# Moving POOL's read of a chunk's states from the scan's end to the next chunk's product

**Profile.** How to read it: one execution, slowest core, us unless ns; L and a number is a source line. 1 busy time by engine, 2 the same in 40 slices (tenths; PEclk the granted TensorE clock), 3 DMA queues, 4 the chain that set the end, 5 groups by cost and what they waited for, 6 DMA issues and landing times.

```text
span 559.0 us, 6530 instructions
## 1 busy us (share of the span) xinstructions
PE 462.9 (83%) x2110; PEld 313.2 (56%) x2110; DVE 377.8 (68%) x663; ACT 392.9 (70%) x661; POOL 193.3 (35%) x188
## 2 busy tenths in 40 slices
PE   5586696579975987998969998999999899987865
PEld 4464573357654764765746664666666566652321
DVE  1326887799979999799998859999431185110820
ACT  3798856858898378698744998765897866854243
POOL 0160871495118971049692103642003000011001
PEclk9988787889999799899998998999999999997989
DMA  7636547132360311800140063000000000000000
GB/s 202 241 124 167 176 149 284 30 94 77 87 126 0 94 41 57 190 1 1 43 129 0 1 150 63 19 2 0 1 1 20 0 2 1 0 19 1 1 0 19
DMA packets 35473, 36.49 MB, mean 65 GB/s; under 512 B 12904, under 2 KB 30832, under 8 KB 35184
## 3 DMA queue, kind: packets, MB, share of 16 engines
q1 hardware_dynamic: 35152, 31.88, 21.6%
q10 hardware_dynamic: 288, 4.19, 1.9%
HBM read 31.61 MB, written 3.28 MB: 62 GB/s over the span
## 4 chain that ended last, share of the span: by engine, by line
PE 34%; DVE 23%; ACT 15%; POOL 11%; issue 9%; DMA 2%; SPq 2%; POOLq 0%; DVEq 0%; ACTq 0%
PE psF L751 8%; PE psS L769 8%; PE psB L708 4%; DVE XX L1809 3%; DVE norm L1806 3%; DVE U L1826 3%; DVE T L1824 3%; DVE T L1828 3%; ACT L1097 3%; ACT hid L1291 2%; ACT L1099 2%; PE psM L819 2%; PE psM L812 2%; POOL G L2165 2%; ACT hS L1140 2%
## 5 line engine op out<-in xcount | busy, mean ns | idle before, releaser
L769 PEld LDWEIGHTS psS<-we2s,hid 128*128 128x128 f32 x1024 | 136.7, 196 | 58.6 <-issue 45.3
L751 PE MATMUL psF<-h,we1s 128*128 128x512 f32 (+1 forms) x320 | 140.8, 531 | 14.9 <-ACT hid L1291 13.3
L769 PE MATMUL psS<-we2s,hid 128*128 128x128 f32 x1024 | 138.7, 280 | 8.7 <-ACT hid L1291 5.1
L1291 ACT ACTIVATE hid<-psF,col 128x512 f32<-128x512 f32 (+1 forms) x160 | 93.2, 598 | 53.3 <-PE psF L751 52.6
L2214 POOL TENSOR_TENSOR QS<-H,qn 128x512 f32<-128x512 f32 x32 | 46.9, 1481 | 95.2 <-DVE H L1834 86.0
L751 PEld LDWEIGHTS psF<-h,we1s 128*128 128x128 f32 x320 | 54.7, 198 | 42.4 <-ACT hid L1291 22.6
L1847 DVE SCALAR_TENSOR_TENSOR acc<-psS,gate,acc 128x128 f32<-128x128 f32 x128 | 36.3, 340 | 33.7 <-PE psS L769 33.7
L1834 DVE TENSOR_TENSOR_SCAN H<-A,T 128x576 f32<-128x576 f32 x32 | 56.0, 1751 | 1.1
L1099 ACT ACT_TABLE_LOAD x41 | 52.6, 1283 | 0.7
L1824 DVE TENSOR_TENSOR T<-wrep,H 128x648 f32<-128x648 f32 x32 | 33.7, 1052 | 13.7 <-DMA wrep<-XX 13.3
L708 PE MATMUL psB<-QS,worep 128*128 128x256 f32 x128 | 33.8, 424 | 7.5 <-POOL QS L2214 7.0
(11 more groups left out here) (195 smaller groups left out, 760.6 us busy)
## 6 DMA issues: line engine op xcount, KB each, us to landing
wrep<-scratch_dram SPq DMA_DIRECT2D x64, 144.0 KB, 3.5
krep<-scratch_dram SPq DMA_DIRECT2D x64, 128.0 KB, 3.0
hid<-fold_mats_dram SPq DMA_DIRECT2D x22, 256.0 KB, 4.1
we1s<-we_dram ACTq DMA_DIRECT2D x1, 2048.0 KB, 7.7
we2s<-we_dram ACTq DMA_DIRECT2D x1, 2048.0 KB, 12.2
wrep<-XX SPq DMA_DIRECT2D x8, 144.0 KB, 3.6
outT_dram<-x SPq DMA_DIRECT2D x4, 256.0 KB, 2.6
scratch_dram<-XX SPq DMA_DIRECT2D x3, 288.0 KB, 2.1
```

The costliest lines, as they stand in the source:

```text
L751: mm(bank[name][:, 0:ncols(w)], we1s[:, e, k * P:(k + 1) * P], h2[w % 2][:, 0:ncols(w)], start=True, stop=True).then_inc(s_hid_mm, 1)
L769: last = mm(bank[name][:, t * P:(t + 1) * P], hid[n % 2][:, k, t * P:(t + 1) * P], we2s[:, e, k, :], start=(k == 0), stop=(k == HT - 1))
L1291: nc.scalar.activation(hid[x_ % 2][:, k, 0:c], psF[n % 2][:, 0:c], ACT.Silu, bias=pc("be1", HT * e + k)).then_inc(s_hid_done, 1)
```

**Starting point.**

| | before |
|---|---|
| median time | 565.84 us |
| the profiled execution | 560.93 us, span 559.0 us |
| busy PE / DVE / ACT / POOL | 462.9 / 377.8 / 392.9 / 193.3 us |
| POOL reads (line 2214) | 32 x 1481 ns, 46.9 us busy |
| idle before the reads, ended by the scan (line 1834) | 86.0 us, 10 times |
| products (line 1824) | 32 x 1052 ns |
| sums over the slots (line 1826) | 32 x 1207 ns |
| scans (line 1834) | 32 x 1751 ns |
| granted TensorE clock, mean | 0.938 |

**Task.**

```python
def step(S, inp):
    qt, kt, vt, at, bt = inp
    at = at[..., None, None]
    bt = bt[..., None, None]
    Sk = jnp.einsum('bhde,bhe->bhd', S, kt)
    outer_Sk_k = Sk[..., :, None] * kt[..., None, :]
    outer_v_k = vt[..., :, None] * kt[..., None, :]
    S_new = at * S - at * bt * outer_Sk_k + bt * outer_v_k
    ot = jnp.einsum('bhd,bhde->bhe', qt, S_new)
    return (S_new, ot)
_, O = jax.lax.scan(step, S0, (q, k, v, a, bgate))
O = O.transpose(1, 0, 2, 3).reshape(b_, n_, c_)
return O @ Wo.T + bo
```

**Modification.** In `read_state` the wait for the scan of the chunk itself becomes, for every chunk but the last of its block, a wait for the product of the next chunk, which DVE issues after that scan. The last chunk of each block keeps the wait for its scan. Nothing else is changed.

```diff
                 g = chunks(w)[i]
                 h = g // CPH
-                pool.wait_ge(s_scan_done, g + 1)
+                if i + 1 < len(chunks(w)):
+                    pool.wait_ge(s_prod_done, g + 2)
+                else:
+                    pool.wait_ge(s_scan_done, g + 1)
                 pool.wait_ge(s_qn_done, w + 1)
                 if h > 0:
                     pool.wait_ge(s_attn_mm, h)
```

**Estimate beforehand.** DVE's recurrence and POOL's preparation bound the time in turn until about 300 us, then TensorE's matmuls. 2 + 0.2 - 1, about 1.2 us slower, gave 567.0 us, 8 times in 10 between 562.5 and 571.0 us.

**Outcome.** The kernel needs nearly the same time, 0.46% more.

The changed kernel takes 567.97 us, the median of 43 runs, against 565.76 us for the kernel before (42 runs). The ratio is 1.0046, 95% interval 1.0028 to 1.0065: about 2.6 us slower (0.0046 x 565.76).

The account below looks back on a forecast made before the run.

Parts of the forecast that it names:

- Slower, by about 1.2 us, 567 us: Whole kernel: 2 + 0.2 - 1, about 1.2 us slower, 567.0 us; chance of slower by over 2% 0.04.
- 2 us for the three later reads: Third block: three reads, 3.52 us, fall beside the solve; 2 us of its time charged, on the chain to the first chunk.
- 0.2 us for the first block's read: First block: its read adds 0.2 us to the time.
- 1 us of gain: Fourth block: reads run beside the sum over the slots; most of 0.92 us moves, 1 us gained on the chain.
- The hold-up behind the routing: Second block: read waits for the product behind the routing, which shrinks by about 1.2 us; POOL's stream slips by about 4.4 us.
- The slack of the solve: Third block: POOL's instruction that the solve waits for would end near 135 us, when the solve began; slack swallows the slip.

**Why the side was right, and half of the reason was not.**

**The main cause.** In the second block POOL's first read stands at the head of POOL's preparation of the third block (decay products, then the key products that TensorE and DVE need), and DVE does the routing between the scan that the read waited for and the product that it waits for now. That one wait holds up the preparation, TensorE stands idle for the key products, and the third block's solve starts 2.63 us later. With this one read moved and all others left as they were the kernel took 568.31 us against 565.58 (1.0041); with all others moved and this one left as it was, 565.14 us (0.9981). With all waits of the change kept, and the third block's decay products put ahead of the read on POOL, the ratio was 0.9999: it is the work behind the read that costs by being late, not the read.

**The sum.** From the second block's first product to the solve it took 33.92 us before and 36.55 us after, 2.63 us more. POOL's first pair of key products ended at +22.67 us before (123.76 - 101.09) and +27.69 us after (132.57 - 104.88), 5.02 us later: 3.54 us of that are the read's slip, and 1.48 us POOL lost on its way from the read's start to them (19.88 us instead of 18.40; its decay products on line 2165 alone took 8.40 us instead of 5.81). TensorE asked for them at +26.79 us before, so 4.12 us of slack swallowed most of it, and the matmuls on them started 0.94 us later. TensorE itself was there sooner, at +24.10 us (132.61 - 3.63 - 104.88), because DVE, with POOL held up, ended the block's third chunk at +16.02 us instead of +21.38; the wait took that gain away. The way from there to the second group took 5.21 instead of 3.53 us, 1.68 us more, on a lower clock. The solve followed the second group by 3.60 us before and 3.61 us after. 0.94 + 1.68 + 0.01 is the 2.63 us.

**Slower, by about 1.2 us, 567 us: right in side, short in size.** Measured 567.97 us, ratio 1.0046, about 2.6 us. The prediction added 2 us for the three later reads, 0.2 us for the first block's read, and took off 1 us of gain; none of the three was borne out. That the total still came near is in good part luck.

**The hold-up behind the routing: right, and a little smaller.** The prediction said that without POOL beside it the routing shrinks by 1.2 us and POOL slips by 4.4 us. From the second block's first product to the next one it took 6.91 us instead of 9.02, 2.1 us less; the routing's tiny instruction of 0.99 us (line 1864) took 0.17. So the read slipped by 3.54 us (7.81 against 4.27).

**The slack of the solve: the step that failed.** The prediction looked at POOL's last instruction for the third block, which the solve waits for, and said that it would end just when the solve began, so that the slack takes up the slip. It did end in time, at +32.32 us. But the solve also waits for DVE's couplings (line 1790), they wait for TensorE, and TensorE waits in its program order for POOL's first key products; that wait ended last. The slack there was 4.12 us against a slip of 5.02 us, and the solve started 2.63 us later, where the prediction had nothing. The solve's own row in the trace before names the couplings, and not POOL, as what released it.

**Two microseconds of the solve, taken by the three reads behind: wrong.** The three reads ran from 137.17 to 140.67 us, before the solve at 141.43 us and partly while DVE waited for TensorE. From the solve's start to the third block's first product it took 21.81 us before and 21.69 us after. The charge of 2 us came near the 2.63 us that were lost, but stood for something else.

**One microsecond gained in the fourth block: wrong, it was nothing.** The two products fell to 0.82 us each, from 1.55 and 1.74 us. But the reads started later, and POOL's next work, the residuals, then met the product with the keys and the scan. DVE in the fourth block after the change:

```profile
248.18 0.82 DVE L1824 TENSOR_TENSOR T<-wrep,H 128x648 f32<-128x648 f32 x1
249.04 1.23 DVE L1826 TENSOR_REDUCE U<-T 128x64 f32<-128x576 f32 x1
250.30 1.11 DVE L1828 TENSOR_TENSOR T<-krep,U 128x512 f32<-128x512 f32 x1
251.45 1.77 DVE L1834 TENSOR_TENSOR_SCAN H<-A,T 128x576 f32<-128x576 f32 x1
```

Before, the last two took 0.69 and 1.36 us in this chunk. From the first to the fourth product of the block it took 14.93 us before and 14.92 us after, from the first to the eighth 37.36 and 37.55 us. The prediction had said that most of the gain would move rather than go; all of it did. The 0.2 us that it charged to the first block can't be told apart from the spread of the runs; with every read but the second block's first one moved, no loss could be measured.

The Trainium skill says in "SBUF — State Buffer", section "Who interferes with whom", that a DVE instruction with two SBUF inputs contends with a GpSimd instruction that reads SBUF, while a reduction on trn2 never does. The traces agree: the sum over the slots took 1178 to 1234 ns before and 1176 to 1227 ns after, whatever ran beside it; the product ranged from 816 to 1827 ns before. In the fourth block POOL had more such work queued behind the read, and shielding one pair exposed the next.

**What stays open.** With that one read of the second block held up by one product more, the time from the second block's first product to the third's grew by 5.84 us over the kernel before, the whole by 0.63% (0.21% to 1.05%), about 3.6 us; how much of a slip the later blocks give back was not followed. Nor was it why the kernel with seven unread matmuls in TensorE's wait, whose third block started 2.78 us later than before (58.51 - 55.73), lost 1.27% (0.48% to 2.07%) as a whole.

**What to carry to other kernels.**

Before a wait is made later, list everything that stands behind it in the program order of the same engine, and follow each piece to all its readers, through other in-order engines too: here the delayed read itself cost nothing that could be measured, and the preparation behind it did. Look at what the other engine does between the old and the new event; with all reads but one on the new wait no loss could be measured, while the one with the routing in between held POOL up by 3.54 us. A collision between two engines is saved only if what the engine that gives way does next does not collide in its turn; in the fourth block it did, and the saving was nothing.

**What the hardware showed that was not expected.**

An idle wait of TensorE also slowed the matmuls that came after it. The granted clock in the stretch from the first to the second group of key products, by the windows of TensorE, was 0.99 before, 0.68 after, and 1.00 in a kernel with seven extra matmuls in the wait, which nobody reads (stretch, us, busy and count, granted clock, DMA share, GB/s):

```profile
127.88:131.41 3.53, 3.53 (x18) 0.99 0.45 127
```

```profile
132.61:137.82 5.21, 5.21 (x17) 0.68 0.76 205
```

```profile
130.66:134.13 3.47, 3.47 (x17) 1.00 0.76 204
```

The stretch after the change by parts, its first pair of matmuls and its end:

```profile
132.61:134.48 1.87, 1.87 (x2) 0.50 0.76 215
...
136.53:137.82 1.29, 1.29 (x7) 1.00 0.79 203
```

After idle waits of 2.94 us (four extra matmuls in the wait), 3.63 us (the change), 6.36 us (only the second block's first read moved) and 8.70 us (that read held up by one product more) the first pair of matmuls took 1.82 to 2.08 us. The granted clock from its start to the next matmul was 0.59 after the shortest of these waits and 0.50, the lower level of 1.2 GHz, after the others; without an idle wait, in four other kernels, the pair took 1.02 to 1.08 us at 0.95 to 1.00, the level of 2.4 GHz. With the wait filled by matmuls that nobody reads, the clock stayed up. So 1.68 of the 2.63 us went with the lower clock and 0.94 us with the lateness. The kernel before had such a stretch too, but ahead of the key products: after an idle wait of 3.47 us, for DVE, the clock was 0.56 from 124.08 to 127.88 us.

```profile
123.12 1.13 PE L769 MATMUL psS<-we2s,hid 128*128 128x128 f32 x8 [3.47 <-DVE acc L1847]
```

```profile
124.08:127.88 3.80, 3.80 (x17) 0.56 0.25 68
```

The Trainium skill says in "TensorE: Matmul & The Clock Gate", section "What's actually happening", that the throttled state is the default and that activity releases it; these rows agree: the clock was 0.50 right after the idle wait and 1.00 again at the end of the stretch, behind the matmuls in between.
